# Attention scores as 64-row matmuls of two heads together, three terms each

**Trace summary.** One profiled execution on the slowest core, in us unless ns is written; L12 is line 12 of the kernel. 1 busy time (PEld: TensorE's weight loads), 2 busy tenths in 40 slices (PEclk: granted clock), 3 DMA queues, 4 the chain that ended last, 5 costly groups with the idle time before them and its releaser, 6 DMA issues.

```text
span 3363.7 us, 58922 instructions
## 1 busy us (share of the span) xinstructions
PE 3319.5 (99%) x18448; PEld 2800.0 (83%) x18448; DVE 2712.3 (81%) x5586; ACT 2107.8 (63%) x4369; POOL 560.8 (17%) x455
## 2 busy tenths in 40 slices
PE   7999999999999999999999999999999999999998
PEld 6788888888888888888888888888888888888886
DVE  7878888778887788887788877888778888778875
ACT  5766666666666666666666666666666666666663
POOL 0111111111211111111111111121111111111111
PEclk9999999999999999999999999999999999999999
DMA  4111122111121111211111211112111121111110
GB/s 132 36 55 55 34 59 62 44 50 44 50 62 44 56 44 43 62 52 53 52 38 56 62 44 50 47 47 62 44 56 48 39 62 53 53 50 41 52 51 26
DMA packets 78299, 173.91 MB, mean 52 GB/s; under 512 B 9920, under 2 KB 9920, under 8 KB 78272
## 3 DMA queue, kind: packets, MB, share of 16 engines
q1 hardware_dynamic: 78272, 173.58, 17.6%
HBM read 72.88 MB, written 33.55 MB: 32 GB/s over the span
## 4 chain that ended last, share of the span: by engine, by line
PE 96%; DVE 2%; issue 1%; ACT 0%; DMA 0%; POOL 0%; SPq 0%; POOLq 0%; DVEq 0%; ACTq 0%
PE group_bank L269 52%; PE score_bank L325 14%; PE o_bank L353 14%; PE turn_bank L336 13%; PE group_bank L313 2%; PE o_bank L361 2%; DVE score_bank L595 0%; PE turn_bank L269 0%; DVE H L644 0%; DVE PT L600 0%; DVE KS L572 0%; DVE osum L608 0%; DVE QS L572 0%; DVE hn L639 0%; DVE acc L639 0%
## 5 line engine op out<-in xcount | busy, mean ns | idle before, releaser
L460 ACT ACTIVATE probs<-score_bank,nmin 128x512 f32<-128x512 f32 x1024 | 704.9, 688 | 787.5 <-DVE nmin L595 716.1
L595 DVE CUSTOM_DVE_ANT_0 score_bank<-score_bank,mask 128x512 f32<-128x512 f32 x1024 | 713.8, 697 | 386.1 <-PE score_bank L325 373.5
L353 PE MATMUL o_bank<-PT,VS 128*128 128x512 f32 x2048 | 726.2, 436 | 0.2
L600 DVE TENSOR_TENSOR PT<-turn_bank,PT 128x512 fp32r<-128x512 f32 x1024 | 702.2, 686 | 8.6 <-ACT PT L467 8.6
L467 ACT CAST PT<-turn_bank 128x512 fp32r<-128x512 f32 x1024 | 599.6, 586 | 127.9 <-PE turn_bank L336 109.1
L325 PE MATMUL score_bank<-KS,QS 128*128 128x512 f32 x2048 | 653.7, 401 | 5.5 <-DVE QS L572 5.1
L336 PE MATMUL turn_bank<-ident,probs 128*128 128x128 f32 x4096 | 613.9, 272 | 6.0 <-DVE PT L600 4.3
L336 PEld LDWEIGHTS turn_bank<-ident,probs 128*128 128x128 f32 x4096 | 496.9, 140 | 115.2 <-DVE PT L600 11.1
L325 PEld LDWEIGHTS score_bank<-KS,QS 128*128 128x128 f32 x2048 | 375.5, 189 | 83.6 <-DVE QS L572 6.0
L269 PEld LDWEIGHTS group_bank<-WV,hT 128*128 128x128 f32 x3072 | 396.9, 189 | 25.3
L792 POOL TENSOR_TENSOR acc<-acc,osum 128x512 f32<-128x512 f32 x128 | 166.0, 1297 | 1508.0 <-DVE osum L617 1503.6
(11 more groups left out here) (69 smaller groups left out, 3160.8 us busy)
## 6 DMA issues: line engine op xcount, KB each, us to landing
KS<-KS SPq DMA_DIRECT2D x256, 256.0 KB, 3.7
acc<-in_x_dram SPq DMA_DIRECT2D x128, 256.0 KB, 2.7
out_dram<-res SPq DMA_DIRECT2D x128, 256.0 KB, 2.0
hn<-in_x_dram SPq DMA_DIRECT2D x31, 1024.0 KB, 5.3
hn<-in_x_dram SPq DMA_DIRECT2D x4, 256.0 KB, 3.1
probs<-in_L_gnn_Wk_dram SPq DMA_DIRECT2D x1, 1024.0 KB, 7.5
probs<-in_L_gnn_Wq_dram SPq DMA_DIRECT2D x1, 1024.0 KB, 10.1
mask<-in_adj_dram SPq DMA_DIRECT2D x1, 1024.0 KB, 11.1
```

The source lines that it names most:

```text
L353: mm = nc.tensor.matmul(o_bank[h % 2][:], VS[:, j, h].rearrange("p s d -> p (s d)"), PT[:, j, s], start=(j == 0 and s == HI), stop=(j == T ...
L460: nc.scalar.activation(probs[:, h % 2, i], score_bank[i % 2][:], ACT.Exp, scale=-1.0, bias=nmin[:, h, i:i + 1], accum_out=sums[:, h, i:i + ...
L595: nc.vector.tensor_tensor_reduce(score_bank[i % 2][:], score_bank[i % 2][:], mask[:, i], 1.0, 3.4e38, ALU.add, ALU.min, nmin[:, h, i:i + 1 ...
L600: nc.vector.tensor_tensor(PT[:, j, LO], turn_bank[j % 2][:], PT[:, j, HI].bitcast(F32), ALU.subtract).then_inc(pt_done, 1)
```

**Starting point.**

- median of 3 runs: 3365.12 us (3364.73 to 3366.37)
- profiled execution, span: 3363.7 us
- TensorE matmul busy: 3319.5 us, 99%, 18448 instructions
- TensorE weight load busy: 2800.0 us, 83%
- VectorE busy: 2712.3 us, 81%
- ScalarE busy: 2107.8 us, 63%
- GpSimd busy: 560.8 us, 17%
- granted TensorE clock: 9 tenths or more in all 40 slices (9 is the top digit)
- DMA: 173.91 MB, mean 52 GB/s

**Computes.**

```python
h = relu(layernorm(x))                      # rows of 512, batch 32, 512 tokens
q, k, v = h @ Wq + bq, h @ Wk + bk, h @ Wv + bv   # 8 heads of 64
scores = einsum('bihd,bjhd->bhij', q, k) / sqrt(64)
scores = scores + where(adj == 0, -1e9, 0)
weights = softmax(scores, axis=-1)
x = x + einsum('bhij,bjhd->bihd', weights, v)
h = relu(layernorm(x))
norm_adj = adj * deg**-0.5 [:, None] * deg**-0.5 [None, :]
x = x + einsum('nm,bmo->bno', norm_adj, h @ W1) + b1
```

**Change tried.** K and Q of a pair of heads are kept as two parts of 128 rows each, the even head on rows 0 to 63 and the odd head on rows 64 to 127, with no second copy of K and no copy by DMA. A score tile is three matmuls over 64 rows, one for each of the three terms, instead of two over 128. Every second quarter TensorE issues one step: one tile of an even head and one of an odd head, term by term in turn, into one score bank for each. The odd head runs two steps behind the even one. Scores run further ahead of the transposes, so `probs` has 12 slots instead of 8. ScalarE and VectorE split K and Q in one operation of 128 rows each instead of two of 64. The order of the groups, with their spread over the quarters, is another; the last two blocks of the graph convolution of a batch are stored a batch later; GpSimd adds the last bias by blocks of tokens instead of by pairs of heads, after the last pair.

```diff
 ORDER = (
-    ("K", 1, 0), ("Q", 1, 0), ("K", 2, 0), ("V", 2, 0), ("Q", 2, 0), ("V", 3, 0), ("K", 3, 0), ("Q", 3, 0),
-    ("G", 0, -1), ("G", 1, -1), ("G", 2, -1), ("X", 0, 1), ("G", 3, -1), ("X", 1, 1), ("L", 0, -1), ("X", 2, 1),
-    ("L", 1, -1), ("X", 3, 1), ("K", 0, 1), ("Q", 0, 1), ("L", 2, -1), ("L", 3, -1), ("V", 0, 1), ("V", 1, 1),
+    ("L", 2, -2), ("L", 3, -2), ("K", 2, 0), ("Q", 2, 0), ("V", 2, 0), ("V", 3, 0), ("K", 3, 0), ("Q", 3, 0),
+    ("G", 0, -1), ("G", 1, -1), ("X", 0, 1), ("G", 2, -1), ("X", 1, 1), ("X", 2, 1), ("G", 3, -1), ("X", 3, 1),
+    ("K", 0, 1), ("Q", 0, 1), ("L", 0, -1), ("V", 0, 1), ("K", 1, 1), ("Q", 1, 1), ("V", 1, 1), ("L", 1, -1),
 )
 
 
-
-PARTS = (3, 3, 2, 3, 2, 3, 2, 3, 2, 2, 2, 3, 3, 3, 3, 2,
-         3, 3, 2, 3, 2, 3, 2, 3, 3, 3, 3, 3, 3, 3, 2, 2)
+PARTS = (2, 3, 2, 3, 2, 3, 2, 3, 2, 3, 2, 3, 2, 3, 3, 3,
+         3, 3, 3, 3, 2, 3, 2, 3, 2, 3, 2, 3, 2, 3, 3, 3)
...
-X_APPLY = ((3, 1), (3, 2), (3, 3), (3, 3))
+X_APPLY = ((3, 0), (3, 1), (3, 2), (3, 2))
...
+AHEAD = TB
+
+
+def step_tiles(step):
+
+    even = [(step // TB, 0, step % TB)]
+    odd = [((step - 2) // TB, 1, (step - 2) % TB)] if step > 1 else []
+    return even + odd
+
+
+def quarter_tiles(n, last):
+
+    return [(p, e, i) for p, e, i in step_tiles(n // 2 + AHEAD) if not (last and p >= PAIRS)]
+
+
+def slot(p, e, i):
+
+    return 6 * e + (2 * (p % 2) + i if i < 2 else 2 + i)
...
-        KS = sb("KS", [P, 2, 2, 2, TOK], F32R)
+        KS = sb("KS", [P, 2, 2, TOK], F32R)
         VS = sb("VS", [P, TB, HEADS, 2, HD], F32R)
-        probs = sb("probs", [P, 2, TB, TOK])
+        probs = sb("probs", [P, 12, TOK])
...
-            def double_k(b, p):
-
-                sp.wait_ge(done["K"], 4 * b + p + 1)
-                sp.dma_start(KS[HD:P, p % 2, 0].bitcast(F32), KS[0:HD, p % 2, 0].bitcast(F32)).then_inc(k_doubled[p % 2], 16)
-                sp.dma_start(KS[0:HD, p % 2, 1].bitcast(F32), KS[HD:P, p % 2, 1].bitcast(F32)).then_inc(k_doubled[p % 2], 16)
...
-            def scores(b, h, i):
-
-                g, pair = GB * b + TB * h + i, h // 2
-                if i == 0 and h % 2 == 0:
-                    pe.wait_ge(done["Q"], PAIRS * b + pair + 1)
-                    pe.wait_ge(k_doubled[pair % 2], 32 * (PAIRS // 2 * b + pair // 2 + 1))
-                need(pe, exp_done, g - 1)
-                for s in (HI, LO):
-                    mm = nc.tensor.matmul(score_bank[i % 2][:], QS[:, pair % 2, h % 2, P * i:P * i + P],
-                                          KS[:, pair % 2, h % 2, s], start=(s == HI), stop=(s == LO))
-                mm.then_inc(scores_ready, 1)
+            def scores(b, tiles):
+
+
+                for p, e, i in tiles:
+                    if i == 0 and e == 0:
+                        pe.wait_ge(done["K"], PAIRS * b + p + 1)
+                        pe.wait_ge(done["Q"], PAIRS * b + p + 1)
+                    need(pe, exp_done[e], TB * (PAIRS * b + p) + i)
+                for l, r in TERMS:
+                    for p, e, i in tiles:
+                        rows = slice(HD * e, HD * e + HD)
+                        mm = nc.tensor.matmul(score_bank[e][:], QS[rows, p % 2, l, P * i:P * i + P],
+                                              KS[rows, p % 2, r], start=((l, r) == TERMS[0]), stop=((l, r) == TERMS[-1]))
+                        if (l, r) == TERMS[-1]:
+                            mm.then_inc(scores_ready[e], 1)
...
-                        if h + 1 < HEADS:
-                            scores(b, h + 1, q)
-                        elif not last:
-                            scores(b + 1, 0, q)
+                        if q % 2 == 0:
+                            scores(b, quarter_tiles(TB * h + q, last))
...
-                    need(act, scores_ready, 2 * TB * (PAIRS * (b + db) + i - 1))
-                    for e in range(2):
-                        rows = slice(HD * e, HD * e + HD)
-                        to = KS[rows, i % 2, e, HI] if kind == "K" else QS[rows, i % 2, e]
-                        cols = bk_cols if kind == "K" else bq_cols
-                        last = nc.scalar.activation(to, psum[rows, :], ACT.Identity, bias=cols[rows, i:i + 1])
-                        if e == 0:
-                            last.then_inc(hi_ready[kind], 1)
+                    need(act, scores_ready[1], TB * (PAIRS * (b + db) + i - 1))
+                    to, cols = (KS, bk_cols) if kind == "K" else (QS, bq_cols)
+                    last = nc.scalar.activation(to[:, i % 2, HI], psum[:], ACT.Identity, bias=cols[:, i:i + 1])
...
-            def exponent(b, h, i):
-                g = GB * b + TB * h + i
-                act.wait_ge(masked, g + 1)
-                if i == 0:
-                    need(act, turned, TB * (HEADS * b + h - 1))
-                nc.scalar.activation(probs[:, h % 2, i], score_bank[i % 2][:], ACT.Exp, scale=-1.0,
-                                     bias=nmin[:, h, i:i + 1], accum_out=sums[:, h, i:i + 1]).then_inc(exp_done, 1)
+            def exponent(b, p, e, i):
+
+                act.wait_ge(masked[e], TB * (PAIRS * b + p) + i + 1)
+                if i in (0, 2):
+                    ago = 4 if i < 2 else 2
+                    need(act, turned, TB * (HEADS * b + 2 * p + e - ago + 1))
+                nc.scalar.activation(probs[:, slot(p, e, i)], score_bank[e][:], ACT.Exp, scale=-1.0,
+                                     bias=nmin[:, 2 * p % HEADS + e, i:i + 1],
+                                     accum_out=sums[:, 2 * p % HEADS + e, i:i + 1]).then_inc(exp_done[e], 1)
...
-                    for e in range(2):
-                        dve.wait_ge(hi_ready[kind], 2 * nth(group, b) - 1 + e)
-                        rows, other = slice(HD * e, HD * e + HD), slice(HD * (1 - e), HD * (1 - e) + HD)
-                        hi = KS[rows, i % 2, e, HI] if kind == "K" else QS[rows, i % 2, e]
-                        lo = KS[rows, i % 2, e, LO] if kind == "K" else QS[other, i % 2, e]
-                        cols = bk_cols if kind == "K" else bq_cols
-                        last = nc.vector.scalar_tensor_tensor(lo, psum[rows, :], cols[rows, i:i + 1],
-                                                              hi.bitcast(F32), ALU.add, ALU.subtract)
+                    to, cols = (KS, bk_cols) if kind == "K" else (QS, bq_cols)
+                    last = nc.vector.scalar_tensor_tensor(to[:, i % 2, LO], psum[:], cols[:, i:i + 1],
+                                                          to[:, i % 2, HI].bitcast(F32), ALU.add, ALU.subtract)
...
-            def mask_scores(b, h, i):
-
-                dve.wait_ge(scores_ready, GB * b + TB * h + i + 1)
+            def mask_scores(b, p, e, i):
+
+                dve.wait_ge(scores_ready[e], TB * (PAIRS * b + p) + i + 1)
                 nc.vector.sem_inc(dve_gate, 1)
-                nc.vector.tensor_tensor_reduce(score_bank[i % 2][:], score_bank[i % 2][:], mask[:, i], 1.0, 3.4e38,
-                                               ALU.add, ALU.min, nmin[:, h, i:i + 1]).then_inc(masked, 1)
+                nc.vector.tensor_tensor_reduce(score_bank[e][:], score_bank[e][:], mask[:, i], 1.0, 3.4e38,
+                                               ALU.add, ALU.min,
+                                               nmin[:, 2 * p % HEADS + e, i:i + 1]).then_inc(masked[e], 1)
...
-            def add_bias(b, p):
-
-                if p == 0:
+            def add_bias(b, t):
+
+                if t == 0:
                     pool.wait_ge(res_free, 16 + 16 * TB * b)
-                pool.wait_ge(att_added, PAIRS * b + p + 1)
-                cols = slice(P * p, P * p + P)
-                nc.gpsimd.tensor_tensor(res[:, :, cols], acc[:, :, cols],
-                                        b1_rows[:, cols].unsqueeze(1).to_broadcast([P, TB, P]),
-                                        ALU.add).then_inc(res_ready, 1)
+                    pool.wait_ge(att_added, PAIRS * (b + 1))
+                nc.gpsimd.tensor_tensor(res[:, t], acc[:, t], b1_rows[:], ALU.add).then_inc(res_ready, 1)
```

More of the change, by code:

```diff
@@ L56, with quarters @@
 X_STATS = ((0, 0), (0, 0), (0, 0), (0, 3))
-X_APPLY = ((3, 1), (3, 2), (3, 3), (3, 3))
+X_APPLY = ((3, 0), (3, 1), (3, 2), (3, 2))
 BEFORE = tuple(zip([("X", c, 0) for c in range(CB)] + [("K", 0, 0), ("Q", 0, 0)]
[L60 to L63, removed]
+                   + [("A", m, 0) for m in range(TB)] + [("K", 1, 0), ("Q", 1, 0), ("V", 0, 0), ("V", 1, 0)],
+                   (0, 1, 2, 3, 0, 1, 2, 3, 2, 3, 0, 1, 0, 1)))
+AFTER = tuple(zip([("L", 2, -2), ("L", 3, -2)] + [("G", i, -1) for i in range(CB)]
+                  + [("L", n, -1) for n in range(TB)], (0, 1, 2, 3, 0, 1, 2, 3, 0, 1)))
+AFTER_HAD = ((0, ("L", 0, -2)), (1, ("L", 1, -2)))
+AHEAD = TB
[7 more added lines that the diff above has]
+    return 6 * e + (2 * (p % 2) + i if i < 2 else 2 + i)
 def parts(group):
     return (None,) if group[0] in "XA" else tuple(range(4))
-def quarters(first, last):
-    run = [("V", 0, 0), ("V", 1, 0)]
```

(156 more changed lines are left out.)

**Estimate beforehand.** TensorE was taken to bound the kernel, with 96% of the chain. Saving 120 us on score slots, less 60 us for passages, netted 60 us; with 5 us charged for stalls, 3363.7 us became 3310 us, range 3240 to 3415 us.

**Effect.** Run time went up by 10.4%.

The changed kernel takes 3716.84 us (3710.52 to 3723.01, four runs) against 3365.74 us before: ratio 1.1043, 95% interval 1.1028 to 1.1059, 351 us slower.

A forecast was written before the change was run, and what follows sets the result against it.

The forecast's parts named there:

- the price of the new order of groups: Order in which TensorE issues its groups: the prediction counted no gain from reordering them.
- stalls at the score banks: TensorE waiting for a score bank, chiefly the odd head's, with some 3 us for mask and exponent: 5 us charged.
- gain of about 0.235 us a step: Score matmuls: even and odd heads side by side take three slots, 0.705 us instead of 0.94; 120 us over 512 steps.
- the two passages between whole and half array: TensorE around each step's score matmuls: estimated at 0.06 us each, 0.12 us a step, 60 us in all.
- full emptying: Strongest case for slower: each passage empties TensorE's pipeline, 2 x 0.166 us a step, kernel 3415 us; slower had chance 0.27.
- the 166 ns by which one matmul's record runs into the next: TensorE: a record lasts 401 ns, the next follows after 235 ns; 166 ns taken as one passage's highest cost.
- Splitting K and Q in one operation each: VectorE, off the path: one operation on 128 rows; Q's split had taken 192 us; no direct gain, help for odd bank.

**Why the prediction was wrong.**

I predicted 3310 us; the kernel takes 3717 us, 351 us more than before. The main cause is a load issued too late by the new order, not the matmuls: with the load of the next batch's tokens (`hn`) issued ahead of the stores of the output, and nothing else changed, the kernel took 3566 us, 150.5 us less. The 351 us come apart as follows.

**Late load of `hn`, 150 us.** The new order ends a batch with the group L 1, the second output block of the graph convolution; SyncE stores that block when it is done, and the load of `hn` waits behind that store in SyncE's program. In the kernel before it stood behind the stores too, but two groups of V came behind the last stored one, and the load was issued 9.6 us ahead of its first use; VectorE waited 3.5 us for it in all. In the changed kernel VectorE reaches the statistics of `hn` at the head of the batch before the data and waits (116.5 us in all), and the mask and the exponent that free a score bank wait behind it; TensorE stops for 3.0 to 4.1 us a batch. Moving the load saved 96 us of waits for score banks, and the mean granted clock rose from 0.977 to 0.992, worth 57 us: 24 of these 29 stops had a stretch at the slow clock begin within 2 us of their end. "TensorE: Matmul & The Clock Gate" of the Trainium skill ("Why this matters for your kernels") advises against idle gaps of TensorE between bursts of matmuls, as they bring the half rate back; the clock of 0.57 in the 8 us from the end of a stop of 3.26 us on agrees, and that of 1.00 behind a stop of 3.04 us shows that not every such gap does so.

The step of the prediction that failed here is the price of the new order of groups: "gain nothing from the reordered groups", which put it at zero, with 5 us charged for stalls at the score banks, where 143.6 us were waited. I judged the order by its engines alone, by how much room mask and exponent have. I did not follow SyncE's list, where an operation that waits holds up all behind it: the new order made the last group of a batch one that a store waits for, straight ahead of the load that the next batch begins with.

**The form of the score matmuls, 81 us** (3566 to 3486 us, with the load early, when the six matmuls of 64 rows in a step, one tile of an even head and one of an odd, were replaced by four of 128 rows, which give another sum and serve for the time alone). Half of the reasoning held: the two heads' matmuls start 3 to 4 ns apart and share one slot of 231 ns, so a step pays three slots instead of four, and the gain of about 0.235 us a step that the prediction counted was there. "TensorEngine Tiling (Array Packing)" of the Trainium skill ("Key Properties") says that different tiles can run weight loads and matmuls in parallel, and the trace agrees. The same section says that changing the tiling mode drains TensorE; the trace agrees in that the gap is about 0.1 us longer on entering the half array and on leaving it. As much again is lost behind the first matmul in each form, which makes four places a step. This is the term that I had mis-sized: I charged 0.12 us a step for the two passages between whole and half array, and they cost 0.39 us, about 0.2 us each. The sum is then 0.39 - 0.235 = 0.16 us a step, which over 512 steps is 80 us, as measured. I had named full emptying (0.33 us a step) as the way to the other side, and even that was too little, since I bounded a passage by the 166 ns by which one matmul's record runs into the next, and left out the weight loads: at a passage the first load starts together with its matmul, and not 0.23 us ahead of it as elsewhere. The kernel before with its score matmuls cut to 64 rows, and nothing side by side, lost 374 us on 1024 tiles, 0.365 us for each visit to the half array.

**The rest of the change, 120 us** (3486 us with early load and whole-array matmuls, against 3366 us). TensorE waited 61 us for VectorE to split G, a product of the graph convolution, into its high and low parts: twice a batch a group took over G's bank only one short piece behind it, inside one quarter (a quarter is what TensorE does between one block's transposes and the next). Moving the quarter borders, so that transposes and a weighted sum stand between, took 48 us off (3566 to 3518 us). If the causes add, 71 us are left. In the kernel with the borders moved 48 us of them are waits for score banks (48.8 us, against 0.4 us before the change). Ten of them, 16 us, fall in the first 200 us; the other 33 us are 63 waits of about 0.5 us, two a batch. The changed kernel has one bank for each head where two took turns; that the single bank is what makes these waits is my reading of the order and was not run by itself. A further 15 us are clock by the same estimate: with the borders moved its mean is 0.993, against 0.997 before. The last 8 us or so stay open. The prediction had 5 us for stalls at the score banks, so that term too was mis-sized, even with the late load out of the way.

**What was right and of no use.** Splitting K and Q in one operation each relieved VectorE (2712 to 2554 us busy) and ScalarE, and the copies of K by DMA went. None of it made the kernel faster: these operations held 0% of the chain that ended last before the change.

**What to carry to other kernels.**

Two matmuls on two halves of the array do share a slot, but each visit to the half array costs about 0.4 us around it, so a visit has to hold enough of them: here one slot (0.23 us) was saved per visit, and by these figures two would have been needed to gain. When the order of groups changes, read the DMA queue's list as well as the engines': find what each load waits behind, and when its reader needs it. Stops of TensorE like these, of 3.0 to 4.1 us, are to be priced with the slow clock that mostly follows them, here over half as much again (57 us on 96 us).

**What the runs showed of the hardware.**

Passing from whole to half array and back shows in four gaps between matmul starts and not in two: the median went from 231 to 327 ns on entering, from 233 to 332 ns between the first and the second matmul on the same rows, from 232 to 323 ns on leaving, and by about 0.1 us behind the first matmul that follows. Behind transposes the gap on entering went from 28 to 203 ns, but there the next gap had been 320 ns already, so the visit as a whole cost about the same. The same figures came with pairs on both halves and with one half alone (337 ns between its two), so they belong to the passage and not to the pairing. And the two causes added up within 5 us: 150.5 us for the early load and 76.5 us for whole-array matmuls, one at a time, and 231.3 us together.
